# Entangled query and key states laid out in DRAM with real and imaginary parts side by side: 8 wide loads a block and six stores

## What was changed

The buffer `states` (five planes of 128 rows) becomes two: `q_dram` by head, part and channel, and `k_dram` with sixteen such heads, eight of keys as (x, y) and eight as (y, -x), so y of the keys is stored twice. A token tile's queries, real and imaginary, are then one load of 32 partitions, and its keys another: 8 loads a block in place of 16, with the same bytes and the same 512 bytes in each contiguous run. The keys' four stores of 256 KB stay on ScalarE's queue. The queries' two stores of 256 KB move to SyncE's queue, right ahead of the block's first loads, and the loads wait for these too.

```diff
-    states = nc.dram_tensor("states", [STATES, P, BT], F32, kind="Internal").ap()
+    q_dram = nc.dram_tensor("q_dram", [NH, 2, HD, BT], F32, kind="Internal").ap()
+    k_dram = nc.dram_tensor("k_dram", [2 * NH, 2, HD, BT], F32, kind="Internal").ap()
...
+            def store_queries(k):
+                sp.wait_ge(d2_ready.sem, d2_ready.value(k))
+                if k >= 1:
+                    sp.wait_ge(qk_loaded, 16 * 2 * T * k)
+                for c in range(2):
+                    sp.dma_start(q_dram[:, c], xy1[:, c, 0, :]).then_inc(queries_stored, 16)
+
             def load_states(k, t):
 
-                sp.wait_ge(states_stored, 48 * (k + 1))
+                sp.wait_ge(states_stored, 64 * (k + 1))
+                sp.wait_ge(queries_stored, 32 * (k + 1))
...
-                src = states.rearrange("e (h d) n -> d (e h) n", d=HD)
-                for c in range(2):
-                    rows = slice((2 * t + c) * HD, (2 * t + c + 1) * HD)
-                    at = slice(t * P, (t + 1) * P)
-                    sp.dma_start(q_rows[rows, t * NH:(t + 1) * NH, :], src[:, c * NH:(c + 1) * NH, at]).then_inc(qk_loaded, 16)
-                    sp.dma_start(k_rows[rows, :, :], src[:, (2 + c) * NH:(4 + c) * NH, at]).then_inc(qk_loaded, 16)
+                rows, at = slice(2 * t * HD, (2 * t + 2) * HD), slice(t * P, (t + 1) * P)
+                sp.dma_start(q_rows[rows, t * NH:(t + 1) * NH, :],
+                             q_dram.rearrange("h c d n -> (c d) h n")[:, :, at]).then_inc(qk_loaded, 16)
+                sp.dma_start(k_rows[rows, :, :], k_dram.rearrange("h c d n -> (c d) h n")[:, :, at]).then_inc(qk_loaded, 16)
...
                 tile_rows(k, 5)
                 tile_rows(k, 6)
                 if exists(n):
+                    store_queries(n)
+                if exists(n):
                     load_states(n, 0)
...
             def store_states(k):
                 if k >= 1:
-                    act.wait_ge(qk_loaded, 16 * 4 * T * k)
-                act.dma_start(states[0:2].rearrange("e p n -> p e n"), xy1[:, :, 0, :]).then_inc(states_stored, 16)
-                act.dma_start(states[2:4].rearrange("e p n -> p e n"), xy1[:, :, 1, :]).then_inc(states_stored, 16)
+                    act.wait_ge(qk_loaded, 16 * 2 * T * k)
+                act.dma_start(k_dram[0:NH, 0], xy1[:, 0, 1, :]).then_inc(states_stored, 16)
+                act.dma_start(k_dram[NH:2 * NH, 0], xy1[:, 1, 1, :]).then_inc(states_stored, 16)
+                act.dma_start(k_dram[0:NH, 1], xy1[:, 1, 1, :]).then_inc(states_stored, 16)
                 act.wait_ge(turned_k.sem, turned_k.value(k))
-                act.dma_start(states[4], sqy[:, 0, :]).then_inc(states_stored, 16)
+                act.dma_start(k_dram[NH:2 * NH, 1], sqy[:, 0, :]).then_inc(states_stored, 16)
```

More of the change, by code:

```diff
@@ L61 @@
 WCOLS = UP + HC * C
-STATES = 5
 MAGNITUDE = 0x7FFFFFFF
@@ L366, in build @@
         states_stored = sem("states_stored")
+        queries_stored = sem("queries_stored")
         qk_loaded = sem("qk_loaded")
@@ L760, in pattern @@
             def pattern(k):
-                pe.wait_ge(qk_loaded, 16 * 4 * T * (k + 1))
+                pe.wait_ge(qk_loaded, 16 * 2 * T * (k + 1))
                 if k >= 1:
@@ L1020, in control1 @@
                 if k >= 1:
-                    act.wait_ge(states_stored, 48 * k)
+                    act.wait_ge(states_stored, 64 * k)
+                    act.wait_ge(queries_stored, 32 * k)
                 act.activation(sqx[:], x1[:], ACT.Square).then_inc(sq1_ready.sem, 1)
@@ L1698, in spread @@
                 if k >= 1:
-                    dve.wait_ge(states_stored, 48 * k)
+                    dve.wait_ge(states_stored, 64 * k)
+                    dve.wait_ge(queries_stored, 32 * k)
                 for z, dst in ((z0p, x1), (z0m, y1)):
```

## The computation

```python
qq = _quantum_encode(q, photonic_phases)      # complex, [tokens, 8 heads, 16]
kq = _quantum_encode(k, photonic_phases)
q_ent = _entangle(qq, entanglement_gates)     # 3 rounds, a head acts on the next
k_ent = _entangle(kq, entanglement_gates)
for c in range(CIRCUITS):                     # 4
    pattern = jnp.einsum('bsid,bsjd->bsij', jnp.conj(sqrt(ratio) * q_ent),
                         sqrt(1 - ratio) * k_ent)
    scores = jnp.abs(pattern) ** 2 * SCALING
    probs = jax.nn.softmax(scores, axis=-1)
    ...                                       # weighs the values, clips, sums over c
x = x + attention(layernorm(x)) + experts(layernorm(x))
```

## Where the time went without the edit

| what | value |
|---|---|
| median of three runs | 1115.19 us (1110.77 to 1117.71) |
| the profiled execution's own time | 1114.86 us |
| its span | 1113.1 us |
| mean granted TensorE clock | 0.862 |
| PE / DVE / ACT / POOL busy | 70% / 66% / 58% / 43% of the span |
| SyncE's and ScalarE's DMA traffic (q1, one row of the page) | 273582 packets, 80.66 MB, 45.9% of 16 engines |
| stores of states | x32 of 512 KB and x16 of 256 KB |
| loads of states | x128 of 64 KB (q_rows) and x128 of 128 KB (k_rows) |

### Its profile

One profiled execution on the slowest core, in us unless ns is written; L12 is line 12 of the kernel. 1 busy time (PEld: TensorE's weight loads), 2 busy tenths in 40 slices (PEclk: granted clock), 3 DMA queues, 4 the chain that ended last, 5 costly groups with the idle time before them and its releaser, 6 DMA issues.

```text
span 1113.1 us, 28203 instructions
## 1 busy us (share of the span) xinstructions
PE 777.0 (70%) x10300; PEld 652.5 (59%) x10300; DVE 732.1 (66%) x1313; ACT 649.6 (58%) x1079; POOL 479.6 (43%) x435
## 2 busy tenths in 40 slices
PE   3333077889778947869787787777949778777753
PEld 2231066768666745758676676656737566656642
DVE  6666238587857657688677667777845757675625
ACT  3434047665667556766677775764746667757320
POOL 6115711211763156350774274523763273622055
PEclk9975579999889978989799998988989999888855
DMA  7512734949495955948595968768493868768764
GB/s 245 165 32 90 113 71 120 124 131 119 114 174 112 153 95 139 139 133 108 143 184 121 156 133 136 137 130 138 134 156 77 143 132 137 138 127 128 131 95 96
DMA packets 300593, 143.30 MB, mean 129 GB/s; under 512 B 151563, under 2 KB 278187, under 8 KB 299950
## 3 DMA queue, kind: packets, MB, share of 16 engines
q1 hardware_dynamic: 273582, 80.66, 45.9%
q0 software_dynamic: 12544, 31.48, 11.3%
q10 hardware_dynamic: 14336, 29.37, 9.3%
HBM read 65.27 MB, written 57.28 MB: 110 GB/s over the span
## 4 chain that ended last, share of the span: by engine, by line
DVE 20%; PE 16%; POOL 15%; DMA 13%; ACT 12%; issue 12%; SPq 8%; ACTq 2%; DVEq 2%; POOLq 0%
POOL got L1345 7%; DVE xy L1527 6%; PE ps_h L684 3%; DMA sqy<-sqx 3%; POOL sqx L1292 3%; PE ps_f L696 3%; DVE xy L1707 3%; DMA k_rows<-states 2%; PE ps_a L769 2%; SPq L539 2%; DMA xy<-xy 2%; POOL rows_in L1329 2%; SPq L540 2%; POOL xn L1345 2%; DMA rows_out<-turned 2%
## 5 line engine op out<-in xcount | busy, mean ns | idle before, releaser
L1292 POOL TENSOR_TENSOR sqx<-sqx,sqy 128x512 f32<-128x512 f32 x64 | 100.9, 1600 | 434.3 <-ACT sqy L1023 342.3
L684 PE MATMUL ps_h<-turned,w_up 128*128 128x128 f32 x1248 | 183.3, 293 | 21.1 <-DVE w_up L1776 17.5
L684 PEld LDWEIGHTS ps_h<-turned,w_up 128*128 128x128 f32 x1248 | 168.8, 205 | 38.5 <-issue 22.4
L696 PE MATMUL ps_f<-w_res,hid 128*128 x1248 | 174.7, 286 | 0.0
L1345 POOL DMA_INDIRECT got<-rows_out,row_of x104 | 121.0, 1164 | 101.8 <-DMA rows_out<-turned 67.8
L696 PEld LDWEIGHTS ps_f<-w_res,hid 128*128 128x128 f32 x1248 | 161.6, 202 | 1.3 <-issue 0.8
L1329 POOL DMA_INDIRECT rows_in<-xn,row_of x128 | 133.8, 1045 | 38.6 <-issue 38.0
L1109 ACT ACTIVATE hid<-ps_h 128x512 f32<-128x512 f32 x156 | 97.7, 626 | 85.3 <-PE ps_h L684 50.8
L769 PE MATMUL ps_a<-k_rows,q_rows 128*32 128x16 f32 x4096 | 101.7, 248 | 45.6 <-DMA k_rows<-states 41.8
L769 PEld LDWEIGHTS ps_a<-k_rows,q_rows 128*32 128x32 f32 x4096 | 99.3, 210 | 49.5 <-DMA k_rows<-states 44.3
L1776 DVE COPY w_up<-w_res 128x512 f32 x156 | 84.7, 559 | 41.4 <-issue 33.6
(11 more groups left out here) (258 smaller groups left out, 1584.8 us busy)
## 6 DMA issues: line engine op xcount, KB each, us to landing
states<-xy ACTq DMA_DIRECT2D x32, 512.0 KB
k_rows<-states SPq DMA_DIRECT2D x128, 128.0 KB
x_tile<-rows_in SPq DMA_DIRECT2D x156, 64.0 KB, 3.0
rows_out<-turned SPq DMA_DIRECT2D x156, 64.0 KB
q_rows<-states SPq DMA_DIRECT2D x128, 64.0 KB
sqy<-sqx POOLq DMA_DIRECT2D x16, 448.0 KB, 4.9
sqy<-sqx POOLq DMA_DIRECT2D x16, 384.0 KB
rows_in<-v_rows SPq DMA_DIRECT2D x2, 2496.0 KB, 10.8
```

The costliest lines, as they stand in the source:

```text
L684: last = nc.tensor.matmul(ps_h[:, c, :], w_up[:, n % WS, c * P:(c + 1) * P], turned[:, x_turn(n) % FS, 0, :], start=False, stop=(c == HC - 1))
L696: nc.tensor.matmul(ps_f[:, 1, :], hid[:, n % 2, c, :], w2, start=(c == 0), stop=False)
L1292: pool.tensor_tensor(out_, a, b, op).then_inc(sig.sem, 1)
```

## Timing with the edit

Slower: a run takes 3.8% more time than it did.

The changed kernel takes 1154.99 us (median of 4 runs, 1146.35 to 1163.12) against 1116.1 us for the kernel before (also 4 runs): a ratio of 1.0376, with a 95% interval of 1.0329 to 1.0424. It is slower by about 39 us, or 2.4 us for each of the 16 blocks.

A forecast was written before the change was run, and what follows sets the result against it. The prediction took the loads from stored states to the pattern's products, for which TensorE waits, as the bound. Some 1.5 us later in 8 steps made 12 us, less a little for fewer issues: 1125 us, range 1105 to 1138.

The forecast's parts named there:

- the wait for the queries' stores: On SyncE's queue ahead of the loads: 0.7 us of issue, landing 3.5 us later, so the first load slips about 3 us.
- the queue of transfers: Last stretch before the pattern's products: taken as full at a DMA share of 1.19, so shorter issue helps only at the start.
- the wider loads: SyncE's loads: 8 of 16 issues removed, 3.6 us a step, counted as 1 to 1.5 us gained at the start.
- 3 less 1.5: First load about 3 us later against 1 to 1.5 us gained at the front: last load some 1.5 us later.
- 8 of 16 steps: Steps where the later loads set the end, guessed from TensorE's 11 waits: 12 us in all.
- The rival on the other side: Loads' finish hangs on issue, last issued 3.6 us sooner; 1 us in 11 steps gives 1104 us; faster by over 1%: 0.23.

## Looking back

### Why the prediction was wrong

The forecast was 1125 us, with 1105 to 1138 us as its range, and the kernel took 1155 us. The direction was right and the size was not, and most of the loss has another cause than the one given.

**The main cause.** It is the form in which the six stores meet DRAM. With a head's real and imaginary rows side by side (head, part, channel), the 128 rows of one store lie in 8 groups of 16 with gaps between them. With the same six stores, bytes, queues and loads, but rows at one even distance, the kernel took 1100.4 us. With all six split into 8 groups again it took 1160.0 us, and with the rows split into 16 groups of 8 it took 1110.6 us. So 50 us hang on 8 groups in place of 16, and 10 us on having two levels, with the rows of each group turned round. Five such split stores in place of its three, put into the kernel before with its 16 loads, made it 1181.1 us.

**How that acts.** A store in 8 groups keeps half as many transfers going. Of the first block's six stores, in the kernel with all six split, 6.9 packets were in flight on the mean and more than 9 in 2% of the time; with 16 groups it was 11.9 and 78%, with rows at one even distance 13.2 and 81%. A packet of 2 KB took 84 to 85 ns in each, and the six stores took 10.9, 7.1 and 5.2 us from first packet to last. The page also counts 8 packets less for each store at equal bytes. By the Trainium skill, DMA: Bandwidth & Descriptors, section "Why a DMA increments its semaphore by 16 and not by 1", a transfer is spread over the largest number of DMA engines, up to 16, that divides the slowest dimension of both of its sides. By that rule a store whose outer level is 8 heads gets 8 engines. The trace agrees, with some 8 packets in flight and 8 packets less for each store; it does not name the engines. No run had 16 groups with gaps between them, so a share of the gaps in the 50 us is not excluded by the times alone.

**Where the time goes.** ScalarE issues four such stores in each step ahead of an expert tile's GELU. It is held for 3.7 us, where it was 2.3 us before and 2.1 us with six plain stores. It then copies the tile's rows late, and SyncE, which waits for them, comes to the queries' stores 2 us later than with plain stores. The queries' own stores take 5.2 us to land (the mean of 15 waits of SyncE's queue), not 2.9, and the loads wait for them. The runs suggest that one of the two at a time is mostly absorbed. With the queries' stores alone split, and ScalarE held for 2.2 us, the kernel took 1112.3 us, 12 over six plain ones. With the wide loads and all stores on ScalarE in plain rows, which hold it for 3.6 us but leave SyncE no stores of its own to wait for, it took 1111.7 us. With both it was 1155.0 us, and 1160.0 us with all six stores split and a channel's two parts side by side. The keys' stores, split on top of the queries', cost 48 us. In the timelines SyncE then comes 2.0 us later in each step, the queries' stores land 0.5 us later, and the products start 3.4 us later. How the 48 us divide between ScalarE's own work and the later products was not isolated by a run.

**The first step that failed: the new form of the stores was not in the sum.** The prediction weighed SyncE's queue and the bytes. It took the going from three stores to four on ScalarE, in a new row order, as free, and let the queries' stores land as fast as the plain ones before. That form alone is worth 50 to 60 us: 1160.0 us against 1110.6 us with 16 groups and 1100.4 us with plain rows. ScalarE's idle time for issue ahead of the GELU went from 19.6 to 44.5 us. This term was missing, and it is the largest.

**The second: the wait for the queries' stores was mis-sized.** The slip of the first load was put at 3 us a step, with 0.7 us to issue the two stores and 3.5 us to land them. They took 1.3 us and 5.2 us on the mean, since they are split too. Together with SyncE's later start, the first load slipped by 7.8 us, 13.7 us after ScalarE's first store and not 5.9. With plain rows the slip was 3.2 us (9.0, not 5.9): the step was sound for the form of store that it assumed.

**The third: the queue of transfers was taken as full, and the wider loads as worth at most 1.5 us.** A DMA share over 1 did not mean that the rate was at its limit: the core moved 129 GB/s at a share of 1.13, and 178 GB/s at 1.05 with the wide loads. From the first load to the products it took 13.4 us, not 19.0, while the core moved 163 to 178 GB/s in place of 112 to 129. The way from load to products is 5.6 us shorter a step. With the wide loads alone, which start earlier, it was 3.0 us shorter (16.0, not 19.0), and the products began 1.7 us sooner. All but the forms of the stores taken together is a gain: six plain stores with 8 wide loads is 1.1% faster than the kernel before.

**Two errors cancelled.** The loads were forecast to end some 1.5 us later, and the products did begin 2.2 us later after the first store (27.1, not 24.9 us). But this was 7.8 less 5.6 us, not 3 less 1.5, so that the two come near each other is luck. And the loss was forecast to count in 8 of 16 steps, 12 us in all, while the steps of the changed kernel are 3.1 us longer on the mean (64.6, not 61.5 us from one block's first store to the next one's, blocks 1 to 14).

**The rival on the other side** (the loads hang on issue, 1104 us) did not come, since the stores outweighed it. It named a real saving: issue went from 9.6 to 5.3 us a step. How much of the shorter way to the products is due to that, and how much to cheaper transfers, was not isolated. Moving the queries' stores to SyncE's queue alone, in the kernel before, cost 8 us; with the wide loads, and plain rows, the same move gained 9 us (1111.7 to 1102.8 us).

**The clock does not order the times.** In the profiled executions the mean granted clock fell from 0.862 to 0.837, and TensorE's busy time rose by 44 us. But the other three executions of the changed kernel had 0.871 to 0.876 and took 1146.4 to 1163.1 us, and the slowest kernel here, 1181 us, had 0.825 to 0.867 in its four.

### What to carry to other kernels

Look at a DMA's access pattern level by level, on both sides, before judging its bytes and the length of its runs: in these kernels a store whose outermost level has 8 groups was slower to issue and to move than one with 16 or 128, at the same bytes and the same 2 KB runs. Such a loss may show only together with another: a held ScalarE or a late landing alone cost some 10 us here, and both together 55 to 60. When a layout is changed for the sake of the reader, cost the writer's form as well, and cost it on the engine that issues it. Interleaving the two parts row by row (channel, then part) gave the wide loads and kept each store's rows at one even distance.

### What was not expected of the hardware

- With 8 loads of 32 partitions under way the core moved 163 to 178 GB/s, and with 16 loads of 16 partitions 112 to 129 GB/s, with the same bytes and the same 512-byte runs. The share of SyncE's queue was 45.9% with 16 loads, and 37.3% with 8 loads and more bytes. Why was not tried.
- The length of the issue of one 256 KB store was 331 ns with plain rows, 569 ns with 16 groups of 8 and 654 ns with 8 groups of 16 (medians of the first of four); the last of four took 465, 618 and 1401 ns.
- Two stores of 512 KB and two of 256 KB, back to back on ScalarE's queue with interleaved rows, took 3.35 us of issue (medians 593, 638, 910 and 1208 ns), while four of 256 KB with rows at even distance took 1.72 us (331, 444, 480 and 465 ns). How much of it is due to the bytes in flight was not tried.
